# One block from the second attention on: third layer's key parts in the map's first pass, values and first queries in its second

**Profile.** One profiled execution on the slowest core, in us unless ns is written; L12 is line 12 of the kernel. 1 busy time (PEld: TensorE's weight loads), 2 busy tenths in 40 slices (PEclk: granted clock), 3 DMA queues, 4 the chain that ended last, 5 costly groups with the idle time before them and its releaser, 6 DMA issues. The chain is left out here.

```text
span 834.0 us, 20813 instructions
## 1 busy us (share of the span) xinstructions
PE 708.6 (85%) x7951; PEld 489.4 (59%) x7954; DVE 566.2 (68%) x1436; ACT 408.1 (49%) x733; POOL 392.9 (47%) x884
## 2 busy tenths in 40 slices
PE   2589899998999999999699458368999999688884
PEld 1256667775666666666587314236767676476663
DVE  3787677865677766765378697546778786457673
ACT  3367577764222222222366218446677776445551
POOL 7577456763103201010464202867656646558863
PEclk9899999998999999999999667769999999979997
DMA  4655333204443234451010000044333320001011
GB/s 135 177 164 182 109 91 94 63 3 104 103 103 78 66 64 103 102 109 20 25 40 14 0 0 1 26 123 133 103 91 99 99 75 3 15 13 51 28 38 38
DMA packets 63170, 60.13 MB, mean 72 GB/s; under 512 B 4496, under 2 KB 54368, under 8 KB 62816
## 3 DMA queue, kind: packets, MB, share of 16 engines
q1 hardware_dynamic: 62352, 54.85, 25.7%
q10 hardware_dynamic: 720, 3.95, 1.3%
HBM read 31.26 MB, written 2.36 MB: 40 GB/s over the span
## 5 line engine op out<-in xcount | busy, mean ns | idle before, releaser
L82 POOL TENSOR_SCALAR n_eps_var<-n_mv 128x4 f32<-128x4 f32 (+1 forms) x30 | 11.8, 393 | 197.7 <-DVE n_mv L73 183.5
L662 ACT ACTIVATE m_silu<-ps_s 128x512 f32<-128x512 f32 x64 | 38.2, 597 | 118.8 <-PE ps_e L700 117.3
L302 DVE TENSOR_REDUCE a_rowmax<-ps_s 128x8 f32<-128x1024 f32 x64 | 78.1, 1220 | 21.8 <-PE ps_s L404 20.7
L302 DVE TENSOR_REDUCE a_rowmax<-a_ps_s 128x8 f32<-128x1024 f32 x64 | 78.2, 1221 | 20.0 <-PE a_ps_s L404 18.5
L623 DVE TENSOR_TENSOR m_prod<-m_silu,ps_e 128x512 f32<-128x512 f32 x64 | 43.8, 684 | 52.6 <-ACT m_silu L662 52.6
L344 ACT ACTIVATE a_probs<-ps_e 128x1024 f32<-128x1024 f32 x64 | 65.6, 1025 | 27.2 <-PE ps_e L422 23.9
L344 ACT ACTIVATE a_probs<-a_ps_e 128x1024 f32<-128x1024 f32 x64 | 65.7, 1026 | 26.2 <-PE a_ps_e L422 22.7
L699 PE MATMUL ps_s<-m_xs,wp 128*128 128x512 f32 x128 | 67.4, 609 | 0.0
L700 PE MATMUL ps_e<-m_xs,wp 128*128 128x512 f32 x128 | 66.2, 599 | 0.0
L275 POOL TENSOR_TENSOR a_negmax<-a_zeros,a_rowmax 128x16 bf16<-128x16 f32 x64 | 14.3, 224 | 82.3 <-DVE a_rowmax L302 82.3
L628 DVE TENSOR_TENSOR m_hid<-m_prod,a_parts_t 128x512 f32<-128x512 f32 x64 | 44.3, 692 | 7.0
(11 more groups left out here) (385 smaller groups left out, 1905.2 us busy)
## 6 DMA issues: line engine op xcount, KB each, us to landing
a_parts_t<-a_k_parts SPq DMA_DIRECT2D x96, 128.0 KB, 2.4
a_parts_t<-a_q_parts SPq DMA_DIRECT2D x96, 128.0 KB, 2.6
a_parts_t<-combine SPq DMA_DIRECT2D x16, 768.0 KB, 9.8
a_ctx_b<-ctx_t SPq DMA_DIRECT2D x16, 256.0 KB, 3.4
a_parts_t<-combine SPq DMA_DIRECT2D x16, 256.0 KB, 3.9
x<-x_in SPq DMA_DIRECT2D x8, 256.0 KB, 4.3
a_cs<-ctx_t SPq DMA_DIRECT2D x8, 256.0 KB, 2.7
t_cs<-ctx_t SPq DMA_DIRECT2D x8, 256.0 KB, 2.8
```

Source lines behind the costliest of these rows:

```text
L302: dve.tensor_reduce(self.rowmax[n % self.BUFS][:, :, 4 * half:4 * half + 4], self.ps_s, AX.X, ALU.max).then_inc(self.max_ready, 1)
L662: act.activation(self.silu[k % 2][:], self.ps_g[k % 2], ACT.Silu).then_inc(self.silu_ready, 1)
```

**Timings so far.**

| | before |
|---|---|
| median of 3 runs | 832.16 us (832.13 to 832.52) |
| profiled execution | 835.81 us, its span 834.0 us |
| mean granted TensorE clock | 0.934 of full speed |
| busy TensorE, VectorE, ScalarE, GpSimd | 708.6, 566.2, 408.1, 392.9 us |
| 465 to 485 us | TensorE busy 9.22 of 20 us, clock 0.59; VectorE 14.97 |
| 485 to 505 us | TensorE 11.67 of 20 us, clock 0.67; VectorE 17.77 |
| 505 to 520 us | TensorE 12.22 of 15 us, clock 0.85; ScalarE 12.96 |
| 540 to 555 us | TensorE 8.96 of 15 us, clock 0.50; GpSimd 11.39 |

**Reference program.**

```python
def quant_act_uint8(x):
    s = max(max(x), EPS) / 255.0
    return clip(round(x / s), 0.0, 255.0) * s, s
...
    h = jax.nn.relu(quant_linear(x, w1, b1))     # 128 -> 512
    return quant_linear(h, w2, b2)               # 512 -> 128
...
def _L2_xattn_ref(query, key, value, ...):       # third layer, 16 heads of 8
    q, k, v = heads(query @ Wq.T + bq), heads(key @ Wk.T + bk), heads(value @ Wv.T + bv)
    attn = softmax(einsum('bhqd,bhkd->bhqk', q, k) / sqrt(8))
    out = einsum('bhqk,bhkd->bhqd', attn, v)
    return out @ Wo.T + bo
...
x = x + tanh(g_xattn[1]) * _L1_xattn_ref(_layernorm(x), ctx_1024, ...)
x = x + tanh(g_ffn[1])   * _L1_ffn_ref(_layernorm(x), ...)
x = x + tanh(g_xattn[2]) * _L2_xattn_ref(_layernorm(x), ctx_1024, ctx_1024, ...)
```

**Modification.** The last two program blocks become one. Beside the first pass of the map, the third layer's keys are made group by group, cut into parts and written to a DRAM tensor; beside its second pass the values are made and kept in on-chip memory, and the queries of the first group are made. In the attention the key parts are read from DRAM, and the kept values are spread by ScalarE. To find room, the tiles of the second attention and of the map lie in tiles of the third layer. The first pass finds its largest values over three banks at a time, the products of the second pass go around four banks in place of six. Clearing, set-up products of the tail and some normalisations move.

```diff
+    def context_ahead(self, sp, c):
+        n = c % GROUPS
+        if 3 <= c < GROUPS + 3:
+            sp.wait_ge(self.k_made, c - 2)
+        if c >= GROUPS + 3:
+            sp.wait_ge(self.v_made, c - GROUPS - 2)
+        sp.dma_start(self.ctx_b[c % 3][:], self.ctx_t[GB * n:GB * n + GB].rearrange("b d t -> d b t"))\
+          .then_inc(self.ctx_in[c % 3], 16)
+
+    def write_keys(self, sp, n):
+        sp.wait_ge(self.k_cut, n + 1)
+        sp.dma_start(self.scratch[n], self.k_parts[n % 2][:]).then_inc(self.k_written[n % 2], 16)
+
+    def keys_tensor(self, pe, n, bank):
+        pe.wait_ge(self.ctx_in[n % 3], 16 * (n // 3 + 1))
+        reach(pe, self.k_high, n - 1)
+        pe.matmul(bank, self.w["wkv_t"][:, 0:D], self.ctx_b[n % 3][:].rearrange("p b t -> p (b t)"),
+                  start=True, stop=True).then_inc(self.k_made, 1)
+
+    def keys_scalar(self, act, n, bank):
+        left = (self.k_left, self.q_left)[n % 2]
+        act.wait_ge(self.k_made, n + 1)
+        reach(act, self.k_cut, n - 1)
+        reach(act, self.k_written[n % 2], 16 * (n // 2))
+        act.activation(left[:], bank, ACT.Identity, bias=self.w["bk"])
+        act.activation(self.k_parts[n % 2][:, 0], bank, ACT.Identity, bias=self.w["bk"]).then_inc(self.k_high, 1)
+
+    def keys_gpsimd(self, pool, n):
+        left = (self.k_left, self.q_left)[n % 2]
+        pool.wait_ge(self.k_high, n + 1)
+        pool.tensor_tensor(left[:], left[:], self.k_parts[n % 2][:, 0], ALU.subtract).then_inc(self.k_rest, 1)
+        self.cut_k(pool, n, left)
+
+    def values_tensor(self, pe, n, bank):
+        c = GROUPS + n
+        pe.wait_ge(self.ctx_in[c % 3], 16 * (c // 3 + 1))
+        reach(pe, self.v_kept, n)
+        for j in range(GB):
+            last = pe.matmul(bank[:, T * j:T * j + T], self.ctx_b[c % 3][:, j], self.w["wkv_t"][:, D:2 * D], start=True, stop=True)
+        last.then_inc(self.v_made, 1)
+
+    def values_scalar(self, act, n, bank):
+        act.wait_ge(self.v_made, n + 1)
+        act.activation(self.kept_values[n], bank, ACT.Copy).then_inc(self.v_kept, 1)
...
+            if self.ahead:
+                self.spread_written(sp, n)
+            else:
+                self.spread(sp, n, 1, self.k_parts[n % 2], self.K_PARTS, (self.k_high, self.k_step, self.k_cut))
...
+    def spread_written(self, sp, n):
+        rows = self.scratch[n].rearrange("(i p) c t -> i p c t", i=16)
+        for written in self.k_written:
+            sp.wait_ge(written, 16 * GROUPS // 2)
+        for slot, part in enumerate(self.K_PARTS):
+            sp.dma_start(self.parts_t[n % 3][slot:128:8, 1], rows[:, :, part]).then_inc(self.part_in[n % 3], 16)
...
         n = self.group(s, 0)
-        if n is not None:
+        if n is not None and not self.ahead:
...
+            source = self.ps_a
+            if self.ahead:
+                act.wait_ge(self.v_kept, n + 1)
+                source = self.kept_values[n].rearrange("t (b c) -> t b c", b=GB)
             act.activation(self.v_aug[n % 2][:].rearrange("t b (p a) e -> t (b p) (a e)", a=2)
                            .rearrange("t n (o e) -> t n o e", e=self.DK)[:, :, 0:7:6],
-                           self.ps_a.rearrange("t b (p a e) -> t (b p) a e", a=2, e=self.DK),
+                           source.rearrange("t b (p a e) -> t (b p) a e", a=2, e=self.DK),
                            ACT.Copy).then_inc(self.v_ready, 1)
...
+            if n == 1:
+                self.after.invert(pool, 0, 1)
+                self.heads.normalise(pool, 0)
             if n == 3:
-                self.after.invert(pool, 0, 2)
+                self.after.invert(pool, 1, 2)
+                self.heads.normalise(pool, 1)
             if n == 5:
                 self.after.invert(pool, 2, 4)
+            if n == 6:
+                self.heads.gpsimd(pool, 2)
...
     def scalar(self, act):
+        heads = self.heads
+        heads.keys_scalar(act, 0, self.bank(6))
         act.wait_ge(self.x_scaled, 1)
         act.wait_ge(self.magic_set, 1)
         for n in range(GROUPS):
             reach(act, self.xq_ready, n - 1)
             act.activation(self.xi[n % 2][:], self.x_t[:, GT * n:GT * n + GT], ACT.Identity, bias=self.magic[:],
                            scale=self.s_x_inv[:, 0:1]).then_inc(self.rounded, 1)
+            if n > 0:
+                heads.keys_scalar(act, n, self.bank(6 + n % 2))
+        heads.values_scalar(act, 0, self.bank(6))
+        heads.clear_parts_scalar(act, 1)
         act.wait_ge(self.h_scaled, 3)
         for n in range(GROUPS):
             reach(act, self.hq_ready, n - 1)
             for f in range(self.FT):
                 i = self.FT * n + f
                 act.wait_ge(self.again, i + 1)
-                act.activation(self.u[n % 2][:, f], self.bank(i % 6), ACT.Relu, bias=self.bias_h[:, f:f + 1],
+                act.activation(self.u[n % 2][:, f], self.bank(i % 4), ACT.Relu, bias=self.bias_h[:, f:f + 1],
                                scale=self.scale_h[:, f:f + 1]).then_inc(self.u_ready, 1)
+            if n + 1 < GROUPS:
+                heads.values_scalar(act, n + 1, self.bank(6))
+            if n == 5:
+                heads.scalar(act, 1)
...
+        heads = self.heads
+        heads.keys_tensor(pe, 0, self.bank(6))
         turn_peak(0)
         pe.wait_ge(self.w_taken, 2)
         for n in range(GROUPS):
             pe.wait_ge(self.xq_ready, n + 1)
-            reach(pe, self.h_seen, n - 1)
             for f in range(FT):
-                last = pe.matmul(self.products(n % 2)[:, f], self.w1_t[:, f], self.xq[:, GT * n:GT * n + GT], start=True, stop=True)
-            last.then_inc(self.h_made, 1)
-        pe.wait_ge(self.h_seen, GROUPS)
+                i = FT * n + f
+                k = i // 3
+                if i % 3 == 0:
+                    reach(pe, self.h_seen, k - 1)
+                last = pe.matmul(self.products(k)[:, i % 3], self.w1_t[:, f], self.xq[:, GT * n:GT * n + GT], start=True, stop=True)
+                if i % 3 == 2 or i == self.UNITS - 1:
+                    last.then_inc(self.h_made, 1)
+            if n + 1 < GROUPS:
+                heads.keys_tensor(pe, n + 1, self.bank(6 + (n + 1) % 2))
+        heads.values_tensor(pe, 0, self.bank(6))
+        pe.wait_ge(self.h_seen, self.TRIPLES)
+        pe.wait_ge(heads.k_high, GROUPS)
         turn_peak(1)
         for n in range(GROUPS + 1):
             if n < GROUPS:
                 for f in range(FT):
                     i = FT * n + f
-                    reach(pe, self.u_ready, i - 5)
-                    pe.matmul(self.bank(i % 6), self.w1_t[:, f], self.xq[:, GT * n:GT * n + GT], start=True, stop=True)\
+                    reach(pe, self.u_ready, i - 3)
+                    pe.matmul(self.bank(i % 4), self.w1_t[:, f], self.xq[:, GT * n:GT * n + GT], start=True, stop=True)\
                       .then_inc(self.again, 1)
+            if n + 1 < GROUPS:
+                heads.values_tensor(pe, n + 1, self.bank(6))
             if n == 0:
                 pe.wait_ge(self.out_step, 9)
                 pe.wait_ge(self.h_scaled, 1)
@@ -1234,70 +1327,29 @@
                   .then_inc(self.out_turned, 1)
             if n > 0:
                 outputs(n - 1)
+            if n == 5:
+                heads.tensor(pe, 1)
...
         with nc.Block() as block:
             @block.sync
             def _(sp):
-                a.context(sp, 0)
-                a.context(sp, 1)
+                for n in range(2, GROUPS):
+                    a1.context(sp, n)
+                for c in range(3):
+                    a.context_ahead(sp, c)
+                for n in range(GROUPS):
+                    a.write_keys(sp, n)
+                    a.context_ahead(sp, n + 3)
+                for c in range(GROUPS + 3, 2 * GROUPS):
+                    a.context_ahead(sp, c)
                 a.sync(sp)
                 tail.context(sp, 0)
                 for t in range(tail.STEPS):
@@ -1982,16 +2058,28 @@
 
             @block.gpsimd
             def _(pool):
-                a.clear_values(pool)
+                norm_1.invert(pool, 7, 8)
+                pool.memset(m1.magic[:], m1.MAGIC).then_inc(m1.magic_set, 1)
                 a.clear_maxima(pool)
                 tail.setup_gpsimd(pool)
-                a.gpsimd(pool, 1)
+                for s in range(2, m1.LAST):
+                    if s < GROUPS:
+                        a1.normalise(pool, s)
+                    if 4 <= s < GROUPS + 4:
+                        norm_b.invert(pool, s - 4, s - 3)
+                a.keys_gpsimd(pool, 0)
+                pool.wait_ge(m1.x_scaled, 1)
+                a.clear_parts(pool, 0)
+                for n in range(1, GROUPS):
+                    a.keys_gpsimd(pool, n)
+                a.clear_values(pool, 0)
+                m1.gpsimd(pool)
                 norm.invert(pool, 4, 6)
-                a.gpsimd(pool, 2)
-                norm.invert(pool, 6, 8)
-                a.gpsimd(pool, 5)
                 a.gpsimd(pool, 7)
```

(80 more changed lines are left out.)

152 lines of the change are left out of this document (69 added, 83 removed).

**After the run.** Run time went down by 0.9%.

The changed kernel takes 825.54 us (median of 9 runs, 823.77 to 828.95); the kernel before, beside it, 832.94 us (median of 9, 832.13 to 837.6). The ratio is 0.991, 95% interval 0.989 to 0.9931: faster by 7.4 us, where about 20 us were forecast. The profiled executions are 824.93 us (span 823.0 us) after, and 835.81 us (span 834.0 us) before.

The account below looks back on a forecast made before the run. ScalarE was taken to pace the map's second pass, then a seam, then attention bound by TensorE's ordered work. 12.5 + 21.5 - 4.5 - 10 = 19.5 us off 832.2 gave 812.7, so 812 us; range 802 to 823.

Parts of the forecast that it names:

- Seam: Between VectorE's last statistics and the third layer's first scores: 22.4 us goes but for a few microseconds, 21.5 us gained.
- Between the passes and in the first pass: ScalarE's 3.62 us clearing between the map's passes, and GpSimd's three operations per key group slowing the first: 4.5 us added.
- Second pass: Map's second pass: value tile, four banks in place of six, GpSimd's normalising and first queries add 10 us in all.
- The value tile and the four banks: Map's second pass: one more ScalarE tile per group (0.6 us) and four product banks in place of six add 5 us.
- GpSimd's normalisations and the first queries: Map's second pass: GpSimd normalising eight blocks between updates, and first queries going between TensorE and ScalarE, add 5 us.
- Attention: Third layer's attention: eight value and six key products go, each giving back about 0.8 to 1.05 us, 12.5 us gained.

**Why the prediction was wrong.**

The main cause of the measured outcome: the seam between the program blocks went as forecast, 22.95 us to 1.32, but the third layer's keys, made beside the map's first pass, lengthened that pass from 25.1 to 36.8 us. With the key work cut to 8 of 512 columns on all its engines, and GpSimd's clearing moved behind the last key group, the pass took 25.9 us and the kernel 816.4 us; with the clearing moved alone it was 36.8 and 825.2 us. What the keys cost there, 10.9 us, is more than their six products give back in the attention, an estimate of 4.7 us at 0.8 each. No run leaves the keys in the attention with the blocks merged, so their net alone is not measured. Against the forecast, two steps failed: this pass, with what stands behind it up to the second, cost 7.2 us more than its term, and the attention with its start gave 8.8 us less.

- Seam, forecast 21.5 us: right, 21.6 us. (The forecast read the seam as 22.4 us; its marks stand 22.95 us apart.)
- Between the passes and in the first pass, forecast 4.5 us, 3.6 of them for ScalarE's clearing and 0.9 for GpSimd's key operations: this step failed. The clearing cost 0.1 us, since ScalarE had only to be done when VectorE had the scales. The pass cost 11.6 us. The forecast named only GpSimd's operations there, and no order between engines. ScalarE rounds a group's input after two key copies of 0.7 us. These wait for a key product, which stands behind the map's products on TensorE, or for the write of an earlier group's key parts to DRAM. So VectorE, which had set the pace at 2.5 us a group, waited and a group took 3.6 us. With the rounding put ahead of the key copies the pass took 32.9 us. With four buffers for the key parts no copy waited for the write any more, and the pass was 0.4 to 1.6 us shorter than in like stretches: a small share. The forecast missed too that GpSimd's work slows VectorE: with GpSimd's three operations cut to 8 columns and its clearing out of the way, the pass took 31.7 us. The gains of the order and of the short operations were measured each for itself and need not add.
- Second pass, forecast 10 us: 6.6 us. The things named are there, but their sizes are not, and the errors partly cancel. The value tile and the four banks, put at 5 us, cost nothing that shows: from the first group's start to the sixth's it was 15.67 us, before 16.23, though at a granted clock of 0.94 and not 0.75, which may hide a part. GpSimd's normalisations and the first queries, put at 5 us, cost 7.1 us; VectorE waited 3.98 and 3.58 us for updates of x behind them. That part is read from the trace alone, not tried.
- Attention, forecast 12.5 us for 14 products: from the first to the last output product, over ten of them, 7.9 us came back, 0.8 each. That is the lower end of the 0.8 to 1.05 us that was given, since the loop of the exponentials, 3.64 us a step, takes over once a product is gone. The forecast counted nearer the middle.
- The start of the attention, from its first scores to its first output product, where the other four products should have given some 3 us: this step failed as well, as the stretch became 4.2 us longer. The forecast had no term for the order on GpSimd, which computed deviations and cleared a buffer ahead of the second block's maxima. TensorE waited 4.26 us for these, and its granted clock from the first exponential to the first output product was 0.82, where it had been 1.00. With these two pieces of work put behind the first two steps that follow, the stretch from the first exponential to the first update of x fell from 32.4 to 27.5 us, at a clock of 0.91; before it was 28.7 us. How much of that is idle time and how much the clock was not tried apart.

By the marks: 21.6 + 7.9 + 0.7 and 0.1 gained, 11.6 + 0.1 + 6.6 + 4.2 lost, 7.8 us in all. The sign was right, and the range of 802 to 823 us was too low.

A shorter first pass did not always shorten the kernel. With the rounding ahead of the key copies (first pass 32.9 us) the kernel took 825.3 us, and with GpSimd's key operations on 8 columns (31.7 us) 825.6 us. That is no less than the 825.2 us with GpSimd's clearing moved alone, from which both were made, though their first scores came 0.5 and 1.8 us earlier. Between the passes both gave back time (0.8 and 1.9 us), as GpSimd's clearings met VectorE's scales. In the second pass they gave back 1.1 and 1.4 us: TensorE's granted clock was 0.50 for 6 us in both (508 to 514, 510 to 516 us), where with the clearing moved alone it was back at 0.99 from 512 us on, and ScalarE's third group of tiles waited 1.00 and 1.91 us for its products. Why the medians are no lower than the first scores let one expect stays open; the times of one kernel spread by as much as the difference.

**What to carry to other kernels.**

Before work is moved into a stage for its idle engines, follow the order of instructions on each of them: a piece that fits by its time can still stand ahead of the one operation that feeds the stage's slowest engine. Compare what it costs there with what it gives back, not with its own duration: a product of 1.05 us gave back 0.8, since another loop was close behind. Work on GpSimd that nothing waits for is best put behind the first uses of a pipeline, not ahead of them, and away from VectorE's casts.

**What the runs showed of the hardware.**

VectorE's casts and scalings from on-chip memory took longer beside GpSimd's instructions, and the time is in their own record, not in a wait before it. A cast of 128x512 took 0.42 us alone, 0.78 us beside GpSimd's cut of the keys, and 3.82 and 4.82 us beside a clearing of 128x4096. A scaling of 128x4 took 0.23 us alone and 2.45 us where it met that clearing. A reduction from PSUM that ran wholly beside the same clearing took 1.76 us, as it does elsewhere:

```profile
477.45 3.79 POOL L207 MEMSET a_parts_t<- 128x4096 f32 x1
...
478.12 1.76 DVE L1196 TENSOR_REDUCE m_seen_h<-later_ps 128x3 f32<-128x1536 f32 x1 [0.33 <-PE later_ps L1304]
```

The Trainium skill, page SBUF — State Buffer, section "Who interferes with whom", says that copies, casts and tensor-scalar operations can take the port pair that VectorE shares with GpSimd, that whoever issues first holds it for the whole instruction, and that a reduction never contends. These traces agree on the blocking and on the reduction: 4.82 us for a cast of 0.42, 1.76 us for the reduction. Of who goes first they show only this: the cast of 4.82 us is on record from 476.05, beside GpSimd's cut (475.93, 1.21 us), a microsecond ahead of the clearing (477.09), and ends behind it.

Whether a cast meets the clearing was a matter of about a microsecond in the order of arrival: in the changed kernel's trace both casts were over at 477.8 and the clearing, recorded from 477.45, cost nothing. With GpSimd's order changed in the attention's start alone, and so the same code in this stretch, the second cast ended at 480.87, and the pass took 38.6 us in place of 36.8.

TensorE's clock was granted at two levels, 0.50 and 1.00 (1.2 and 2.4 GHz). In the start of the attention the changed kernel's TensorE was busy 1.46 of 2 us at 0.50, then idle for 4 us from 563 us on, and the clock stayed at 0.50 until 571 us and was 1.00 from 573 us.
